# Cross-attention on one core: probabilities and context turned by VectorE and transfers, values in four 64x64 tiles

## The diff under test

- The transposes of the probabilities on TensorE go. VectorE turns the normalised probabilities in 32x32 squares in place, and eight transfers put the squares where they belong.
- The probabilities become the stationary operand of the value products, in tiles of 64 rows by 64 columns, and the values the moving one. The context comes out with queries on the partitions; VectorE turns it in squares from PSUM, and sixteen transfers move them, before it is split in high and low parts.
- Values and output product come one and two slots later than before; ScalarE evacuates the values; keys of a head group are held once. Loads and weight splits are set in other slots.
- The first MLP block's fc1 products go into the last two slots; in the MLP the layer norm of a later block goes behind the low parts of the gelu.

```diff
+            def turn_probabilities(U):
+                e.wait_ge(S.turned, U + 1)
+                ge(e, S.pv_done, U)
+                for a in range(4):
+                    for k in range(2):
+                        row, t = 64 * (a // 2) + 32 * k, 32 * (a % 2)
+                        e.dma_start(pt_sb[row:row + 32, :, t:t + 32], s_sb[32 * a:32 * a + 32, :, 32 * k:32 * k + 32]).then_inc(pt_ld[U % 2], 16)
+
+            def turn_context(U):
+                e.wait_ge(S.cx_turned, 2 * U + 2)
+                ge(e, S.cxlo_done, U)
+                for a in range(4):
+                    for k in range(4):
+                        e.dma_start(cx_raw[32 * k:32 * k + 32, a], turn_sb[32 * a:32 * a + 32, k]).then_inc(cx_ld[U % 4], 16)
...
+            for U in range(LAST):
+                loads(U)
+                turn_probabilities(U)
+                if U >= 1:
+                    turn_context(U - 1)
...
+            def context_high_of(U):
+                e.wait_ge(cx_ld[U % 4], (U // 4 + 1) * 256)
...
+                for a in range(4):
+                    ins = e.activation(context_parts(U, a)[0], cx_raw[:, a], ACT.Copy)
+                ins.then_inc(S.cxhi_done, 1)
...
+            def context_turned(U):
+                e.wait_ge(S.pv_done, U + 1)
+                if U > 0:
+                    e.wait_ge(cx_ld[(U - 1) % 4], ((U - 1) // 4 + 1) * 256)
+                for b in range(2):
+                    e.transpose(turn_sb[:, :, b].rearrange("p k s t -> p s k t"),
+                                ps_c[b][:].rearrange("p (s k f) -> p s k f", k=4, f=32)).then_inc(S.cx_turned, 1)
+
+            def context_low_of(U):
+                e.wait_ge(S.cxhi_done, U + 1)
+                for a in range(4):
+                    hi, lo = context_parts(U, a)
+                    ins = e.tensor_tensor(lo, cx_raw[:, a], hi.bitcast(F32), ALU.subtract)
+                ins.then_inc(S.cxlo_done, 1)
...
+                e.tensor_tensor(s_sb[:, :, 0:Q], s_sb[:, :, 0:Q], rc.unsqueeze(2).to_broadcast([P, 2 * HG, Q]), ALU.mult).then_inc(S.norm_done, 1)
+                e.wait_ge(S.norm_done, U + 1)
+                e.transpose(s_sb[:, :, 0:Q], s_sb[:, :, 0:Q]).then_inc(S.turned, 1)
+                if U >= 2:
+                    context_low_of(U - 2)
...
+                if U >= 1:
+                    context_turned(U - 1)
...
             for b in range(BLOCKS):
-                for j in range(FT):
-                    e.wait_ge(S.m_ghi, b * FT + (j + 1))
-                    e.tensor_tensor(g_lo[:, j, :], g_raw[:, j % 4, :], g_hi[:, j, :].bitcast(F32), ALU.subtract).then_inc(S.m_glo, 1)
-                    if j == 1 and b + 2 < BLOCKS:
-                        m_stats(b + 2)
-                    if j == 4 and b + 2 < BLOCKS:
-                        m_normalise(b + 2)
+                if b > 0:
+                    for j in range(FT):
+                        gelu_low(b, j)
                 if b + 1 < BLOCKS:
                     m_xlo(b + 1)
+                if b + 2 < BLOCKS:
+                    m_stats(b + 2)
...
+            def values(U):
...
+                for i in range(2):
+                    for j in range(2):
+                        for c in range(2):
+                            for b in range(2):
+                                r, o, head = slice(64 * b, 64 * b + 64), P * (2 * i + j), 2 * j + c
+                                ins = e.matmul(ps_c[b][64 * c:64 * c + 64, o:o + K], pt_sb[r, HG * i + head, :],
+                                               v_sb[r, p0 + i, K * head:K * head + K], start=True, stop=True, skip_group_check=True)
+                ins.then_inc(S.pv_done, 1)
...
-            def transposes(U):
-                g, u = U // STEPS, U % STEPS
-                e.wait_ge(S.norm_done, U + 1)
-                for i in range(4):
-                    ins = e.transpose(ps_l[:, 0, P * i:P * i + P], p_sb[:, 2 * i:2 * i + 2, :].rearrange("p a c -> p (a c)"), ident[:])
...
-                for i in range(2):
-                    for j in range(2):
-                        for odd in range(2):
-                            o = P * (2 * j + odd)
-                            blocks = slice(1, 3) if odd else slice(0, 4, 3)
-                            ins = e.matmul(ps_c[i][:, o:o + P], v_sb[:, p0 + i, o:o + K],
-                                           pt_sb[:, 2 * i + j, blocks, :], start=True, stop=True)
-                    ins.then_inc(S.pv_done, 1)
-
-            for U in range(LAST):
-                first, middle, end = projections(U)
+            for U in range(LAST - 1):
                 logits(U)
                 if U > 0:
-                    output(U - 1)
-                if U > 0 and U % STEPS == 0:
-                    finish(U // STEPS - 1)
-                for use in first:
-                    project(use)
-                transposes(U)
-                for use in middle:
-                    project(use)
-                values(U)
-                for use in end:
-                    project(use)
...
+                    values(U - 1)
+                for use in projections(U):
+                    project(use)
+                if U >= 2:
+                    output(U - 2)
+                if U % STEPS == 1 and U > STEPS:
+                    finish(U // STEPS - 1)
```

More of the change, by code:

```diff
@@ L54, in place @@
     return PLACE[idx // HG % GROUPS][idx % HG]
-BIAS_ROWS = {1: 1, 3: 2, 5: 3, 61: 4, 63: 5, 65: 6, 67: 7}
+BIAS_ROWS = {0: 1, 2: 2, 4: 3, 61: 4, 63: 5, 65: 6, 67: 7}
 PARAMETERS = {59: 1, 123: 2}
 def projections(U):
[L66 to L72, removed]
+    n, ph = U // 2, U % 2
+    at = HG * n + HG
+    if U < LAST - 2:
+        uses = ([("V", HG * n + p) for p in range(PAIRS)] + [("Q", at), ("Q", at + 1)] if ph == 0
+                else [("Q", at + 2), ("Q", at + 3)] + [("K", at + h) for h in range(HG)])
+    elif U == LAST - 2:
+        uses = [("V", HG * n + p) for p in range(PAIRS)] + [("F", 0), ("F", 1)]
+    else:
+        uses = [("F", j) for j in range(2, 6)]
     if U in BIAS_ROWS:
-        end = end + [("W", BIAS_ROWS[U])]
+        uses = uses + [("W", BIAS_ROWS[U])]
     if U in PARAMETERS:
[L76 to L81, removed]
+        uses = uses + [("R", PARAMETERS[U])]
+    if U % STEPS == STEPS - 1:
+        uses = uses + [("B", U // STEPS)]
+    if U == LAST - 1:
+        uses = uses + [("F", 6), ("F", 7)]
+    return uses
+PROLOGUE = [("Q", n) for n in range(HG)] + [("K", 0), ("W", 0), ("K", 1), ("K", 2), ("K", 3)]
 def bank_plan():
@@ L87, in bank_plan @@
     for U in range(LAST):
[L88 to L97, removed]
[3 rows of a table removed]
+        seq += projections(U)
+    return {use: (n % 2, seq[n - 2] if n > 1 else None) for n, use in enumerate(seq)}
+PLAN = bank_plan()
+M_BANK = 1 - PLAN[("F", FT - 1)][0]
+PROLOGUE_SPLITS = {("Q", 1): ("k", 1), ("Q", 3): ("q", 2), ("K", 3): ("o", 0)}
+SPLITS = {0: [("v", 1)], 1: [("k", 2), ("o", 1)], 2: [("q", 3), ("v", 2)], 3: [("k", 3), ("o", 2)], 4: [("v", 3)], 5: [("o", 3)],
[3 rows of a table added]
+Z_SPLITS = {10: ("q", 0), 14: ("k", 0), 18: ("v", 0), 22: ("q", 1)}
 def stage_of(U):
@@ L204, in build, with context, context_parts @@
     b2_bc, _ = sp.put("b2_bc", [P, D], F32, w_at["v"] + 8192)
+    last_hi, _ = sp.put("last_hi", [P, 2, HG * P], F32R, w_at["v"] + 16384)
+    last_lo, _ = sp.put("last_lo", [P, 2, HG * P], F32R, w_at["v"] + 20480)
+    def context(U):
+        return (last_hi, last_lo) if U == LAST - 1 else (cx_hi, cx_lo)
+    def context_parts(U, a):
+        return [t[:].rearrange("p i (j c b q t) -> p c q b (i j) t", c=2, b=2, q=2, t=32)[:, a // 2, a % 2] for t in context(U)]
     m_st = [sp.put("m_st", [P, PAIRS, D], F32, shared_at)[0], kv_st]
@@ L252, in evac_of @@
         kind, idx = use
-        return {"Q": S.q_ev, "K": S.k_ev, "V": S.v_ev, "W": S.w_ev, "R": S.prm_ok}[kind], idx + 1
+        return {"Q": S.q_ev, "K": S.k_ev, "V": S.v_ev, "W": S.w_ev, "R": S.prm_ok, "B": S.pbt_ev, "F": S.m_gelu}[kind], idx + 1
     def ge(engine, sem, value):
@@ L277, in z_load, with turn_out @@
                 e.dma_start(z_s[:, i % ZS, :], cp[i]).then_inc(z_ld[i % ZS], 16)
-            def turn(g):
+            def turn_out(g):
                 e.wait_ge(S.xt_done, g + 1)
@@ L309, in _ @@
                     e.dma_start(ct_st[:], cb[0]).then_inc(S.ct_ld, 16)
-                if i == 25:
-                    turn(0)
+                if i == 28:
+                    turn_out(0)
+                    turn_in(0)
                 z_store(i)
@@ L343, in load_residual, with reload @@
                 e.dma_start(x_st[:], tok(scr[g])).then_inc(S.res_ld, 16)
[L345 to L359, removed]
+            def reload(n, group, g, stage):
+                if n == "q" or stage < LAYERS:
+                    if n == "o":
+                        e.wait_ge(S.o_done, g * STEPS + 2 * group + 2)
+                    else:
+                        e.wait_ge({"q": S.q_mm, "k": S.k_mm, "v": S.v_mm}[n], H * g + HG * group + HG)
```

(217 more changed lines are left out.)

164 lines of the change are left out of this document (68 added, 96 removed), and 6 rows, old and new, of the table SPLITS.

## The program it belongs to

```python
def _cross_attention(q_in, kv_in, wq, bq, wk, bk, wv, bv, wo, bo, bias_k, bias_v):
    qh = (q_in @ wq + bq).reshape(b, q_len, H, K)
    kh = (kv_in @ wk + bk).reshape(b, t, H, K)
    vh = (kv_in @ wv + bv).reshape(b, t, H, K)
    kh = jnp.concatenate([kh, bias_k], axis=1)      # bias_k, bias_v broadcast over the batch
    vh = jnp.concatenate([vh, bias_v], axis=1)
    weights = softmax(jnp.einsum('bqhk,bthk->bhqt', qh, kh) / sqrt(K), axis=-1)
    ctx = jnp.einsum('bhqt,bthk->bqhk', weights, vh).reshape(b, q_len, H * K)
    return ctx @ wo + bo

for each of the two layers:
    x = x + _cross_attention(layer_norm(x), ctx, ...)
return x + gelu(layer_norm(x) @ w_fc1 + b_fc1) @ w_fc2 + b_fc2
```

## The kernel as it stood

| | |
|---|---|
| time, median of 3 runs (lowest to highest) | 2357.41 us (2357.32 to 2359.21) |
| the profiled execution: its own time, its span | 2357.61 us, 2355.8 us |
| TensorE matmul busy | 2292.1 us, 97% |
| VectorE busy | 1424.9 us, 60% |
| ScalarE busy | 993.0 us, 42% |
| GpSimd busy | 282.4 us, 12% |
| mean granted TensorE clock | 0.989 |
| 1400 to 2000 us (slots): TensorE busy | 600.0 us of 600.0 |
| 2200 to 2360 us (MLP): TensorE busy | 136.1 us |
| mean of one VectorE pass cx_lo<-ps_c,cx_hi, 128x512 | 691 ns |

### Profiler output for the unedited kernel

The page is one execution under the profiler, slowest core; times in us unless marked ns, Lnnn a source line. Parts: engine busy times, 40 slices in busy tenths (PEclk is TensorE's granted clock), DMA queues, the critical chain, the costliest instruction groups (busy, mean ns, idle before and its releaser), DMA issues.

```text
span 2355.8 us, 40812 instructions
## 1 busy us (share of the span) xinstructions
PE 2292.1 (97%) x16715; PEld 1960.4 (83%) x16715; DVE 1424.9 (60%) x3019; ACT 993.0 (42%) x1729; POOL 282.4 (12%) x341
## 2 busy tenths in 40 slices
PE   8998999999999999999999999999999999997889
PEld 6776888888888888888888888888888888886778
DVE  7996556565656565656665656565656565665443
ACT  6775343434343434343534343434343434335444
POOL 4443110000000000001321000000000000011110
PEclk9999999999999999999999999999999999999999
DMA  5331001010101010103120101010101010212331
GB/s 178 119 83 36 19 10 45 10 46 10 46 10 46 10 45 10 46 29 108 64 55 10 46 10 43 13 40 15 44 12 41 15 38 18 55 56 78 92 91 54
DMA packets 169124, 105.82 MB, mean 45 GB/s; under 512 B 104525, under 2 KB 154091, under 8 KB 168939
## 3 DMA queue, kind: packets, MB, share of 16 engines
q1 hardware_dynamic: 168938, 103.21, 15.4%
HBM read 73.83 MB, written 29.36 MB: 44 GB/s over the span
## 4 chain that ended last, share of the span: by engine, by line
PE 89%; DVE 3%; issue 3%; DMA 2%; POOL 2%; ACT 1%; SPq 0%; POOLq 0%; ACTq 0%
PE ps_pr L982 45%; PE ps_o L1079 15%; PE ps_c L1115 9%; PE ps_l L1063 5%; PE ps_o L1149 4%; PE ps_l L954 3%; PE ps_l L1097 2%; PE ps_o L974 1%; PE ps_c L964 1%; DMA x_st<-x_scratch 1%; POOL x_st L519 1%; DMA out<-x_st 1%; PE ps_pr L943 1%; PE ps_pr L939 1%; PE ps_pr L946 1%
## 5 line engine op out<-in xcount | busy, mean ns | idle before, releaser
L871 DVE TENSOR_TENSOR cx_lo<-ps_c,cx_hi 128x512 fp32r<-128x512 f32 x256 | 177.0, 691 | 297.2 <-ACT cx_hi L638 297.2
L623 ACT ACTIVATE s_sb<-s_sb 128x520 f32<-128x520 f32 x128 | 81.8, 639 | 579.7 <-DVE s_sb L837 579.7
L579 ACT ACTIVATE q_sb<-ps_pr,prm 128x512 f32<-128x512 f32 x256 | 176.3, 689 | 350.6 <-PE ps_pr L982 350.5
L1079 PE MATMUL ps_o<-w_hi_o,cx_hi 128*128 128x256 f32 x1024 | 300.4, 293 | 5.5 <-POOL w_lo_o L480 5.5
L1079 PE MATMUL ps_o<-w_lo_o,cx_hi 128*128 128x256 f32 x1024 | 287.3, 281 | 0.0
L1079 PE MATMUL ps_o<-w_hi_o,cx_lo 128*128 128x256 f32 x1024 | 287.0, 280 | 0.0
L865 DVE COPY pt_sb<-ps_l 64x512 f32<-64x512 f32 x128 | 88.9, 695 | 308.0 <-PE ps_l L1097 308.0
L1115 PEld LDWEIGHTS ps_c<-pt_sb,v_sb 128*128 128x128 f32 x2048 | 249.4, 192 | 13.2 <-ACT pt_sb L628 1.7
L982 PE MATMUL ps_pr<-h_hi,w_hi_q 128*128 128x512 f32 x640 | 254.3, 397 | 0.8 <-DVE h_lo L743 0.8
L982 PE MATMUL ps_pr<-h_lo,w_hi_q 128*128 128x512 f32 x640 | 254.1, 397 | 0.0
L982 PE MATMUL ps_pr<-h_hi,w_lo_q 128*128 128x512 f32 x640 | 254.0, 397 | 0.0
(11 more groups left out here) (149 smaller groups left out, 4238.5 us busy)
## 6 DMA issues: line engine op xcount, KB each, us to landing
x_st<-x_scratch SPq DMA_DIRECT2D x41, 512.0 KB, 3.9
x_turned<-x_st SPq DMA_DIRECT2D x68, 128.0 KB, 3.3
x_t<-x_turned SPq DMA_DIRECT2D x17, 512.0 KB, 3.6
ct_st<-ctx_t SPq DMA_DIRECT2D x16, 512.0 KB, 4.9
x_scratch<-x_st SPq DMA_DIRECT2D x16, 512.0 KB, 2.9
w_raw_q<-weights SPq DMA_DIRECT2D x12, 512.0 KB, 4.3
z_x<-x SPq DMA_DIRECT2D x32, 128.0 KB, 2.3
z_s<-ctx SPq DMA_DIRECT2D x32, 128.0 KB, 2.2
```

The source lines that it names most:

```text
L579: e.activation(q_sb[:, place(idx), :], ps_pr[bank][:], ACT.Identity, bias=parameter(0, layer)[:, head:head + 1]).then_inc(S.q_ev, 1)
L623: e.activation(s_sb[:], s_sb[:], ACT.Exp, scale=SCALE).then_inc(S.exp_done, 1)
L871: e.tensor_tensor(cx_lo[:, i, :], ps_c[i][:], cx_hi[:, i, :].bitcast(F32), ALU.subtract).then_inc(S.cxlo_done, 1)
L1079: ins = e.matmul(ps_o[ph][:, D * i:D * i + D], a[:, i, col], b[:, hg, D * hh:D * hh + D], start=(hg == 0 and i == 0 and hh == 0 and n == 0 ...
```

## A guess before measuring

The prediction took TensorE to bound the attention slots and summed 2357 - 145 (slots) + 10 (waits) - 20 (MLP) = 2202 us. It predicted 2200 us, between 2160 and 2275.

## Measured

Change in run time: +22.6%.

The changed kernel takes 2892.77 us (2886.23 to 2894.18), against 2357.43 us before: 1.226 times as long, with an interval of 1.224 to 1.228. The profiled execution took 2893.88 us, its span is 2892.1 us.

A forecast was written before the change was run, and what follows sets the result against it.

The forecast's parts named there:

- TensorE bounds the slots, and a slot loses 1.13 us: Attention slots: transposes (0.44 us) leave TensorE, value products fall from 1.78 to 1.09 us; 145 us saved over 128 slots.
- The transfers cost packets and bytes, 6 us of a 13.5 us slot, and hide: Attention slots: 24 new transfers, priced at 34 ns a packet, add roughly 6 us each slot but mostly hide.
- The strongest way to end slower: Attention slots: transfers issued serially by one engine miss their slot, TensorE waits 1.5 us or more; about 2400 us, slower 0.08.
- About 10 us of waits: Attention slots: turns mostly hide, with some waits where new transfers meet block loads, about 10 us in all.
- The MLP, about 20 us back: MLP: layer-norm work moved behind the low parts, first block's products put into the last slots; about 20 us saved.

## Review

### Why the prediction was wrong

The prediction said 2200 us, 160 us faster; measured were 2893 us, 535 us slower. The main cause is the issue time of the transfers. One engine issues all 24 of a slot, in 0.67 us each, so 16.1 us go into issuing alone, more than the 14.68 us that a whole slot took before; with the block's other loads and the waits between them the slot grew to 19.36 us. With the same bytes in 6 transfers a slot instead of 24 the kernel took 2231 us; with all 24 transfers but an eighth of the bytes it took 2853 us (a single execution). So the whole loss and more, 662 us between 24 and 6 transfers, hangs on their number, and little on what they carry.

- **TensorE bounds the slots, and a slot loses 1.13 us.** The size was right, the condition fell. The value products in four 64x64 tiles took 1.03 us (forecast 1.09, before 1.78), the transposes' 0.44 us are gone, and with 6 transfers an undisturbed slot took 13.52 us, 1.16 us less than 14.68. In the changed kernel TensorE was 80% busy and its gain lay off the path.
- **The transfers cost packets and bytes, 6 us of a 13.5 us slot, and hide.** This is the step that failed. It priced a transfer by its data (34 ns a packet) and its landing (3.3 us) and left out what the issuing queue spends on it. The trace before had that number: four transfers of 128 KB (x_turned) kept the queue busy for 3.0 us, 0.75 us each. In the runs it was 0.67 us for 32 KB and 0.65 us for 4 KB. The data was even cheaper than forecast: the queue's transfers filled 28.3% of the longer span instead of 15.4%, which is 3.6 us more a slot. The probabilities, forecast to be turned near 7 us into the slot and to land near 11 us, were turned 5.8 us in and landed about 12.4 us in (slot from 1522.8 us), and TensorE waited for them only 1.2 us in the whole kernel. The context is what did not hide: it was turned by 1533.3 us, its sixteen issues ran to 1544.7 us, and ScalarE, with the evacuations behind it, could start on it at 1546.0 us. TensorE's waits in the slots, nearly all for such evacuations, came to 513 us, against 48 us with 6 transfers.
- **The strongest way to end slower.** It named the right mechanism, transfers issued one after another by one engine, but priced it at 0.4 us a slot above the old period and 2400 us, and gave everything slower a chance of 0.08. The measured excess is 4.7 us a slot. The issues alone, with the block's other loads, take 16.8 us a slot, 2.1 us above the old period; the other 2.6 us are waits of the queue. More than half of these come once a block: the layer-norm output of the next block queues behind the sixteen context issues, VectorE and ScalarE stand in order behind its arrival, and the next transfers behind them. VectorE waited 76 us for it in four blocks. Beside this the granted clock of TensorE fell: 0.50 for 4 us after a pause, 0.90 in the mean where it was 0.989. The same 18,251 matmuls were busy for 2304.8 us at 0.90, and for 2146.9 us at 0.991 with 6 transfers. How much of these 158 us lay on the path, and so how much of the 535 us the clock alone makes, was not measured.
- **About 10 us of waits.** Even without the queue's load this was too small. With 6 transfers three blocks in a row, from 1417.0 us, took 112.9 us each in the mean, 4.7 us more than eight slots of 13.52 us; before, 118.3 us against eight of 14.68 us, 0.9 us more. That is 3.8 us a block, an estimated 60 us over 16 blocks. At least 39.5 us of it are TensorE's waits behind the turned layer-norm output, which ScalarE waits for in front of its evacuations.
- **The MLP, about 20 us back.** Right in sign and near in size. TensorE's wait for the low parts of the gelu fell from 27.1 us to 3.7 us, and from the first fc2 product to the end it is 2892.1 - 2712.6 = 179.5 us instead of 2355.8 - 2147.7 = 208.1 us. Both stretches hold the same 1,104 matmuls, and 12 us of the gain is that these were busy for 172 us instead of 184 us, at a granted clock of 1.00 instead of 0.93. From the last logits to the end, a stretch that now also holds values and output products of a slot more, it is 229 us in the changed kernel instead of 238 us, and 209 us with 6 transfers.

A second issuer takes most of the loss away. With the sixteen context transfers issued by GpSimd, at 0.49 us each, and the same data moved, the kernel took 2397 us in a single execution. It stayed 1.7% above the kernel before. In its trace a loop of issues, landing, high part, low part and next turn took some 14 to 17 us from one slot to the next. The Trainium skill, page "DMA: Bandwidth & Descriptors", section "Issuing engines are not separate DMA queues", says that issuing on several engines saves only the issuing time, "which is usually small relative to the DMA itself". The runs agree that this time is what is saved: the context transfers landed after 2.0 us from GpSimd and 1.9 us from SyncE. They disagree on its size here: 0.67 us an issue beside that landing, and while the landings overlap, the issues of a queue did not, so that 24 of them took 16.1 us.

### What to carry to other kernels

Price a small transfer twice: its data on the DMA engines, and its issue on the queue of the engine that starts it; in these runs the second came in series and hardly changed with the size, and the number of transfers times that cost must stay well under the period of the loop (with 12 transfers, 8 us of a 13.5 us slot, 70 us were still lost against 6). Read it from the trace before, as the busy time of the issuing queue over existing transfers, before moving work from a compute engine to transfers. Then look for what is queued behind the new ones, since an urgent load waits for all the issues in front of it.

### What the runs showed of the hardware

In a row of new transfers an issue on SyncE's queue took about 0.6 us (0.7 us for the x_turned transfers) plus 0.04 us to the next, whether it carried 4 KB, 32 KB or 128 KB, and whether it spanned 32 or 128 partitions (0.60 us in the median for 128 KB of 1 KB packets, 0.66 us for 128 KB of 128 B packets). On GpSimd it took 0.49 us. Other issues were not all alike: the same 512 KB load of x_t took 0.37 us in the kernel before, where the queue was idle in front of it, and 0.58 us in the changed kernel, right behind a context issue; why was not tested.

Beside its data each new transfer on SyncE's queue counted 16 more packets. A slot has 2,560 packets of data, and the queue's count grew by 2,944 a slot with 24 transfers, 2,752 with 12 and 2,656 with 6. The context transfers issued by GpSimd counted their 512 packets of data and none more.

Value products with 64 rows and 64 columns of weights, ordered so that four tiles follow each other, took 32 ns a record of 128 columns, against 111 ns a record of 128 columns on the full array. A record of the full array covers four times the tile, so the gain is less than this ratio: the values of a slot took 1.03 us in 32 records, where they took 1.78 us in 16.
